# A four-layer graph network on one core: ranks' loads put first, edge marks and turned x made in mid pass, node phases in runs of 1, 1, 2 and 4 tiles

**Profiler page.** The page is one execution under the profiler, slowest core; times in us unless marked ns, Lnnn a source line. Parts: engine busy times, 40 slices in busy tenths (PEclk is TensorE's granted clock), DMA queues, the critical chain, the costliest instruction groups (busy, mean ns, idle before and its releaser), DMA issues. The chain is left out here.

```text
span 5191.1 us, 85531 instructions
## 1 busy us (share of the span) xinstructions
PE 3706.3 (71%) x19356; PEld 2738.9 (53%) x19357; DVE 3476.6 (67%) x7037; ACT 1537.4 (30%) x3649; POOL 3844.1 (74%) x4217
## 2 busy tenths in 40 slices
PE   5677677766666666664888888877764787778784
PEld 3554444453444444443666666656653566666662
DVE  6565422246888888864777777779976566666665
ACT  0000000033333333351222222248873222222225
POOL 6777777747777777767777777769977777777773
PEclk7555655578888888885555555569987777777776
DMA  9921222215555555535666666659994667767762
GB/s 285 307 53 52 59 53 53 53 50 156 171 167 173 167 171 166 171 101 138 174 173 173 173 173 174 174 171 309 319 294 135 209 212 216 217 211 212 218 209 69
DMA packets 747370, 877.74 MB, mean 169 GB/s; under 512 B 211429, under 2 KB 496368, under 8 KB 747188
## 3 DMA queue, kind: packets, MB, share of 16 engines
q1 hardware_dynamic: 428788, 385.87, 24.9%
q0 software_dynamic: 142752, 319.89, 22.7%
q10 hardware_dynamic: 175648, 170.18, 9.7%
HBM read 568.59 MB, written 306.99 MB: 169 GB/s over the span
## 5 line engine op out<-in xcount | busy, mean ns | idle before, releaser
L623 POOL DMA_INDIRECT L_gath<-in_x,src x832 | 790.8, 950 | 266.5 <-issue 224.1
L623 POOL DMA_INDIRECT L_gath<-tab,src x832 | 795.3, 956 | 256.7 <-issue 245.8
L623 POOL DMA_INDIRECT L2a_gath<-tab_h,src x832 | 790.0, 949 | 253.9 <-issue 252.9
L623 POOL DMA_INDIRECT L_gath<-tab_kv,src x832 | 789.2, 949 | 254.2 <-issue 227.3
L690 PE MATMUL L_pW<-L_pick,L_gath 128*128 128x128 f32 x1664 | 603.0, 474 | 257.1 <-DMA L_gath<-in_x,src 160.4
L690 PEld LDWEIGHTS L_pW<-L_pick,L_gath 128*128 128x128 f32 x1664 | 408.6, 302 | 502.3 <-issue 249.3
L720 DVE TENSOR_TENSOR f_sums<-f_sums,L_pW 128x512 f32 x208 | 143.2, 688 | 541.5 <-PE L_pW L690 541.3
L984 PE MATMUL L_pM<-L_hid,w_W 128*128 128x512 f32 x416 | 296.1, 801 | 180.6 <-DVE L_acc L1022 179.4
L1123 PEld LDWEIGHTS L2a_pZ<-w_M,L2a_hid 64*128 64x128 f32 x1664 | 370.1, 325 | 79.5 <-issue 79.5
L1123 PE MATMUL L2a_pZ<-w_M,L2a_hid 64*128 64x1 f32 x1664 | 387.7, 351 | 0.0
L999 DVE SCALAR_TENSOR_TENSOR L_sent<-b_W1w,L_weight,L_gath 128x128 f32<-128x128 f32 x832 | 236.5, 346 | 191.3 <-DMA L_gath<-tab,src 190.1
(11 more groups left out here) (331 smaller groups left out, 8116.1 us busy)
## 6 DMA issues: line engine op xcount, KB each, us to landing
L_seed<-seed SPq DMA_DIRECT2D x416, 256.0 KB, 4.9
run<-L_back ACTq DMA_DIRECT2D x208, 264.0 KB
seed<-L_zeros SPq DMA_DIRECT2D x52, 1024.0 KB
run<-L_back ACTq DMA_DIRECT2D x208, 256.0 KB, 4.6
sent<-L2a_gath ACTq DMA_DIRECT2D x208, 256.0 KB, 3.0
L_sent<-sent SPq DMA_DIRECT2D x208, 256.0 KB, 4.3
run<-L_back SPq DMA_DIRECT2D x208, 256.0 KB, 4.6
L2a_seed<-seed SPq DMA_DIRECT2D x208, 128.0 KB, 2.3
```

The source lines that it names most:

```text
L623: gp.indirect_dma_start(out=gath[k][:, t, :], out_offset=None, in_=table, in_offset=bass.IndirectOffsetOnAxis(ap=g["src"][:, tile:tile + 1 ...
```

**Timings so far.**

| what | value |
|---|---|
| time, median of 3 runs | 5183.84 us (5182.78 to 5195.24) |
| profiled execution, its own time | 5192.85 us |
| its span in the profile | 5191.1 us |
| GpSimd (POOL) busy | 3844.1 us, 74% of the span |
| TensorE (PE) busy | 3706.3 us, 71% |
| VectorE (DVE) busy | 3476.6 us, 67% |
| POOL instructions in 20 to 40, 40 to 60, 60 to 80 us | 13, 8, 17 |
| granted clock of TensorE in 300 to 500 us | 0.50 |
| DMA share in 100 to 220 us, and in 300 to 900 us | 1.07, and 0.20 to 0.21 |

**Reference program.**

```python
edge_index = jnp.stack([src, dst])
x = _layernorm(x + _L0(x, edge_index, weight))       # layer 0
x = _layernorm(x + _L1(x, edge_weight, src, dst, ...))  # message MLP, segment_max, update MLP
x = _layernorm(x + _L2(x, edge_index, ...))          # gated graph convolution
x = _layernorm(x + _L3(x, edge_index, ...))          # attention over incoming edges

def _L0(x, edge_index, weight):
    msgs = x[src]
    agg_sum = jax.ops.segment_sum(msgs, dst, num_segments=n)
    agg_mean = agg_sum / jnp.maximum(counts, 1.0)[:, None]
    h = jnp.concatenate([x, agg_mean], axis=-1)
    return h @ weight
```

**Patch.** The first edge pass: the order of the loads on SyncE's queue puts the two inputs of the ranks and the lane-wise destinations ahead of those of the edge marks. The edge marks are made by VectorE after the first stretch behind the half of the pass, and stored after the zero fills of `seed`. The transposes of x are made three runs at a time at the start of each stretch of the second half, in buffers that the ranks have used. The four window offsets of a batch are loaded into registers together, before the wait for the gathered rows. The node phases of layers 0 to 2 are cut at the tiles in `NODE_RUNS`, 15 runs instead of 13, and layer 0 loads the registers of a run at once into windows that all have their own place.

```diff
--- before.py
+++ after.py
+def values(nc, eng, line, most):
+
+    return nc.values_load_multi_w_load_instructions(line, engines=[eng.engine], min_val=0, max_val=most)[1]
...
+    def sync_src(self, sp):
+        sp.dma_start(self.g["src"][:, :], self.d["src"]).then_inc(self.s_src, 16)
+
     def sync_first(self, sp):
         d, chunk = self.d, lambda a: a.rearrange("(p i) -> p i", p=P)
-        sp.dma_start(self.g["src"][:, :], d["src"]).then_inc(self.s_src, 16)
...
         sp.wait_ge(self.s_mask, 2)
-        sp.dma_start(chunk(g["fresh"]), self.far[0][:, :]).then_inc(self.s_w, 16)
+        sp.dma_start(chunk(g["fresh"]), self.far[0][:, :]).then_inc(self.s_marks, 16)
...
     def sync_last(self, sp):
-        sp.wait_ge(self.s_w, 16 * (len(self.loads) + 9))
+        sp.wait_ge(self.s_w, 16 * len(self.loads))
+        sp.wait_ge(self.s_marks, 16 * 9)
...
-    def tensor_first(self, pe, pX):
+    def turn_x(self, pe, pX, n):
         g = self.g
-        pe.wait_ge(self.s_id, 2)
         pe.wait_ge(self.s_x, 16)
-        for n in range(NB):
-            room(pe, self.s_tc, n, 2)
-            for t in tiles_of(n):
-                m = pe.transpose(pX[n % 2][:, cols(t - n * BT)], g["x"][:, t, :], g["ident"][:, :])
-            m.then_inc(self.s_tp, 1)
-        pe.wait_ge(self.s_tc, NB)
+        room(pe, self.s_tc, n, 2)
+        for t in tiles_of(n):
+            m = pe.transpose(pX[n % 2][:, cols(t - n * BT)], g["x"][:, t, :], g["ident"][:, :])
+        m.then_inc(self.s_tp, 1)
...
-        pX = [ph.ps("pX"), pW[1]]
+        pX = ph.ps("pX")
...
-            setup.sync_first(sp)
+            setup.sync_src(sp)
             ranks.sync_first(sp)
             beside.sync_before(sp)
+            setup.sync_first(sp)
             ranks.sync_lines(sp)
+            pipeline(sp, BATCHES, DEEP, [(0, beside.sync_stage(sp))])
             setup.sync_rows(sp)
-            pipeline(sp, BATCHES, DEEP, [(0, beside.sync_stage(sp))])
             beside.sync_after(sp)
             beside.all_filled(sp)
             setup.sync_last(sp)
...
             ranks.tensor_first(pe, beside.tri, beside.s_tri, setup.s_id, pR, pW[0])
-            setup.tensor_first(pe, pX)
-
             def into_ranks(n, k, r):
                 need(pe, s_pick, n)
                 room(pe, s_add, n, 2)
                 pe.matmul(pW[k % 2][:, :], beside.nought[:, :], nought_row, start=True, stop=False, skip_group_check=True)
+                at = values(nc, pe, ranks.tile_off[0:1, bass.ds(n * BT, BT)], BE - P)
                 landed(pe, s_gath, k, r, BT)
                 for t in range(BT):
-                    at = pe.value_load(ranks.tile_off[0:1, bass.ds(n * BT + t, 1)], min_val=0, max_val=BE - P) if t else 0
-                    m = pe.matmul(pW[k % 2][:, bass.ds(at, P)], gath[k][:, t, :], pick[k % SLOTS][:, t, :], start=False, stop=t == BT - 1, skip_group_check=True)
+                    m = pe.matmul(pW[k % 2][:, bass.ds(at[t], P)], gath[k][:, t, :], pick[k % SLOTS][:, t, :], start=False, stop=t == BT - 1, skip_group_check=True)
                 m.then_inc(s_turn, 1)
...
-            pe.wait_ge(setup.s_w, 16 * (len(setup.loads) + 9))
+            pe.wait_ge(setup.s_w, 16 * len(setup.loads))
             for first, end, parts in stretches:
                 for n in parts:
+                    setup.turn_x(pe, pR, n)
+                for n in parts:
+                    need(pe, setup.s_tc, n)
                     room(pe, s_added, n, 1)
                     for t in tiles_of(n):
-                        m = pe.matmul(pX[0][:, cols(t - n * BT)], g["xT"][:, cols(t)], g["w"]["W0x"][:, :], start=True, stop=True)
+                        m = pe.matmul(pX[:, cols(t - n * BT)], g["xT"][:, cols(t)], g["w"]["W0x"][:, :], start=True, stop=True)
                     m.then_inc(s_own, 1)
                 pipeline(pe, end, DEEP, [(0, into_ranks)], first=first)
...
-            setup.vector_first(v)
...
                 pipeline(v, end, DEEP, [(0, marks), (1, add)], first=first)
+                if first == half:
+                    setup.vector_first(v)
 
         @block.scalar
         def _(act):
-            setup.scalar_first(act, pX)
+            setup.scalar_first(act, pR)
...
-def fetch_rows(gp, index, table, got, s_got, s_go):
-    for n in range(NB):
-        for tile in tiles_of(n):
-            gp.indirect_dma_start(out=got[:, tile, :], out_offset=None, in_=table,
-                                  in_offset=bass.IndirectOffsetOnAxis(ap=index[:, tile:tile + 1], axis=0)).then_inc(s_got[n], 16)
...
-        win, s_win = slot("win", [P, BT, P]), ph.sem("win")
+        win, s_win = ph.sb("win", [P, NT, P]), ph.sem("win")
...
-    s_got = ph.slot_sems("got", NB)
-    s_own = ph.slot_sems("own", NB if layer == 2 else 0)
+    s_got = ph.slot_sems("got", RUNS)
+    s_own = ph.slot_sems("own", RUNS if layer == 2 else 0)
     s_scat, s_tout = (ph.slot_sems(n, COMBS) for n in ("scat", "tout"))
     block = ph.block()
     own_rows = g["xT"].rearrange("p (t f) -> p t f", f=D)
-    banks = lambda n: -(-len(tiles_of(n)) // per)
-    bank_at = lambda n: n * ring
+    tiles = lambda n: range(NODE_RUNS[n], NODE_RUNS[n + 1])
+    head = lambda n: NODE_RUNS[n]
+    count = lambda n: NODE_RUNS[n + 1] - NODE_RUNS[n]
...
+        for n in range(RUNS if layer else 0):
+            for tile in tiles(n):
+                gp.indirect_dma_start(out=got[:, tile, :], out_offset=None, in_=table,
+                                      in_offset=bass.IndirectOffsetOnAxis(ap=index[:, tile:tile + 1], axis=0)).then_inc(s_got[n], 16)
...
-                room(v, s_turn, n, NSLOTS)
-                for t in range(m):
-                    at = v.value_load(g["node_base"][0:1, n * BT + t:n * BT + t + 1], min_val=0, max_val=NP - 1)
-                    ins = v.tensor_copy(win[k][:, t, :], g["sums"][:, bass.ds(at, P)])
+                at = values(nc, v, g["node_base"][0:1, span(n)], NP - 1)
+                for j, tile in enumerate(tiles(n)):
+                    ins = v.tensor_copy(win[:, tile, :], g["sums"][:, bass.ds(at[j], P)])
                 ins.then_inc(s_win, 1)
...
-        steps(NB, NSLOTS, {0: [(0, prep), (2, gather_up), (3, turned)],
+        steps(RUNS, NSLOTS, {0: [(0, prep), (2, gather_up), (3, turned)],
...
+NODE_RUNS = [0, 1, 2, *range(4, NT, BT), NT]
...
```

More of the change, by code:

```diff
@@ L241, in __init__ @@
         (self.s_src, self.s_dst, self.s_w, self.s_x, self.s_same, self.s_id, self.s_mask, self.s_tp, self.s_tc, self.s_link,
-         self.s_rim, self.s_open) = (ph.sem(n) for n in ("src", "dst", "w", "x", "same", "id", "mask", "tp", "tc", "slink", "rim", "open"))
+         self.s_rim, self.s_open, self.s_marks) = (ph.sem(n) for n in ("src", "dst", "w", "x", "same", "id", "mask", "tp", "tc", "slink", "rim", "open", "marks"))
         w, wide = g["w"], g["wide"]
@@ L285, in sync_rows @@
         sp.wait_ge(self.s_mask, 2)
-        sp.dma_start(chunk(g["fresh"]), self.far[0][:, :]).then_inc(self.s_w, 16)
+        sp.dma_start(chunk(g["fresh"]), self.far[0][:, :]).then_inc(self.s_marks, 16)
         sp.wait_ge(self.s_mask, 3)
-        sp.dma_start(chunk(g["ends"]), self.far[1][:, :]).then_inc(self.s_w, 16)
+        sp.dma_start(chunk(g["ends"]), self.far[1][:, :]).then_inc(self.s_marks, 16)
         sp.wait_ge(self.s_mask, 4)
-        sp.dma_start(chunk(g["low"]), self.low[:, :]).then_inc(self.s_w, 16)
-        sp.dma_start(chunk(g["low8"]), self.low8[:, :]).then_inc(self.s_w, 16)
+        sp.dma_start(chunk(g["low"]), self.low[:, :]).then_inc(self.s_marks, 16)
+        sp.dma_start(chunk(g["low8"]), self.low8[:, :]).then_inc(self.s_marks, 16)
         for j in range(2):
             sp.wait_ge(self.s_mask, 5 + j)
-            sp.dma_start(chunk(g["dst2"][j, :]), self.halves[j][:, :]).then_inc(self.s_w, 16)
+            sp.dma_start(chunk(g["dst2"][j, :]), self.halves[j][:, :]).then_inc(self.s_marks, 16)
         sp.wait_ge(self.s_open, 1)
-        sp.dma_start(g["open"].rearrange("(a j) t -> a j t", a=1), self.opens[:, :, :]).then_inc(self.s_w, 16)
+        sp.dma_start(g["open"].rearrange("(a j) t -> a j t", a=1), self.opens[:, :, :]).then_inc(self.s_marks, 16)
         whole = TILES // P
-        sp.dma_start(g["head_of"][:, 0:whole], d["dst_lane"][0:1, 0:whole * P].rearrange("a (c p) -> p (a c)", p=P), allow_slow_non_contiguous=True).then_inc(self.s_w, 16)
-        sp.dma_start(g["head_of"][0:TILES - whole * P, whole:whole + 1], d["dst_lane"][0:1, whole * P:TILES].rearrange("a p -> p a"), allow_slow_non_contiguous=True).then_inc(self.s_w, 16)
+        sp.dma_start(g["head_of"][:, 0:whole], d["dst_lane"][0:1, 0:whole * P].rearrange("a (c p) -> p (a c)", p=P), allow_slow_non_contiguous=True).then_inc(self.s_marks, 16)
+        sp.dma_start(g["head_of"][0:TILES - whole * P, whole:whole + 1], d["dst_lane"][0:1, whole * P:TILES].rearrange("a p -> p a"), allow_slow_non_contiguous=True).then_inc(self.s_marks, 16)
         sp.wait_ge(self.s_same, 16)
     def sync_last(self, sp):
```

(80 more changed lines are left out.)

**Predicted.** GpSimd's issue of indirect transfers was taken to set the time in most stretches. Gains of 10 us (first pass), 19 (first node phase) and 1 (tail) sum to 30 us, giving 5,154 us, range 5,140 to 5,167.

**Effect.** About level: a run takes 0.31% less time than it did.

The changed kernel takes 5171.21 us (median of 20 runs, 5161.04 to 5179.31) against 5185.60 us of before in the same runs (5182.75 to 5195.44): a ratio of 0.9969, with a 95% interval of 0.9963 to 0.9976. That is 14.4 us less, where 31.6 us under those 5185.60 us had been forecast (30 by the sum, from 5183.84). The profiled execution of the changed kernel took 5168.4 us by its own time, with a span of 5166.7 us. The median and the profiled pair differ, since the profiled execution of before, 5192.85 us, lay above its median.

What follows compares the result with a forecast made beforehand.

Steps and rivals of the forecast that it cites:

- the first pass: First edge pass: GpSimd gathers about 1.25 us apart set the time; earlier first matmul, at about 35 us, gains 10 us.
- the first node phase: Node phase of layer 0: first scatter sooner and scatters lasting 72 us instead of 75, together 19 us gained.
- the tail: End of the first edge pass: a shorter tail, 1 us gained.
- The marks: First edge pass: moved marks, 12 us of VectorE, and short TensorE bursts behind an eight-deep ring, booked as no loss.
- Its first half: First node phase: a first run of one tile meets five short or faster steps, so first scatter 16 us sooner.
- One term under it: First node phase, VectorE's window copies: four register loads at once save about 1.5 us in a run of four.
- The step that failed: First node phase: from the fourth run GpSimd at 1.29 us a tile is the limit; scatters last 72 us, not 75.
- the 59.4 us of these waits: Scatters' waits for ScalarE's tables: 44 us stand before the first scatter of the first node phase.
- The two further steps: Node phases: two more runs cost nothing in the sum; two more steps per phase appear only in the slower case.
- The second and third node phase: Layers 1 and 2: fetches stand ahead of the scatters on GpSimd, so smaller runs change nothing and two more cost nothing.
- The way to the other side: Bursts at the half and two more steps per node phase reach the path, zero fills take the early start: 5,190 us; slower 0.02.

**Why the prediction was wrong: the first pass was right, the first node phase gave nothing.**

The kernel became 14.4 us faster where some 30 had been forecast. In the traces the first edge pass gave its share, and the first node phase nothing: there GpSimd does not set the pace, but a closed chain of ScalarE and TensorE that takes 6.17 us for a run of four tiles, where GpSimd needs 5.16, and two more runs are two more turns of that chain.

**The first pass was right, and in the traces it is the whole gain.** The forecast was that GpSimd makes a gather each 1.25 us, that it lost 11 us early because the first batch was consumed only after its ring of 32 gathers was full, that the first matmul would come at about 35 us, and that 10 us would be gained and 1 in the tail, from the last gather to the first window copy of the node phase. Measured: that matmul starts at 34.44 us instead of 53.93, the one long wait of GpSimd for TensorE, 10.85 us, is gone, the last gather's row ends 12.4 us sooner, at 1047.4 us (in the traces of three other kernels with this same first pass at 1048.0, 1049.2 and 1050.2, so 9.6 us sooner at the least), and the tail is 1.5 us shorter. Together 13.9 us, of the 14.4 us by which the medians differ (ratio 0.9969, 0.9963 to 0.9976). With the changed first pass alone, and the old node phases, the kernel was 10.9 us faster than before by the ratio (0.9979, 0.9970 to 0.9988); so by the times some microseconds of the gain may still lie elsewhere. With the loads back in their old order and the rest as changed, GpSimd waited once for 4.16 us, where the kernel before waited 10.85: about 4 us are the order's, and most of the rest must come from moving the marks and the transposes, which no run put back alone. The marks, 12 us of VectorE moved to the middle of the pass, and the transposes cost nothing, as was said: after the first gather no gap before one is over 0.6 us in the whole pass. By the Trainium skill, "Perfetto Trace Analysis", section "DMA Instruction — SWDGE (GPSIMD)", the row of such a transfer ends when its descriptors are written and not when the data has landed; the trace agrees, the row of the last gather of the changed kernel ends at 1047.4 us, and the matmuls that wait for its data start at 1050.20.

**The first node phase was wrong by its whole size: 19 us less were booked, and in the two profiled executions it took 1.5 us more.** Its first half was right: the first scatter was to come 16 us sooner, and it came 35.1 - 18.7 = 16.4 us sooner after the first window copy. (One term under it was too large: loading four registers at once was to save about 1.5 us in a run of four, and it saves 0.9.) The step that failed is the next one, "From the fourth run on GpSimd at 1.29 us a tile is the limit; scatters last 72 us instead of 75". They last 92.9 us. GpSimd was not the limit, before or after: it waited for ScalarE's tables in each run. The prediction had split the 59.4 us of these waits and set aside the 44 us ahead of the first scatter; the other 15 us, between the scatters of this same phase, it did not use. The two further steps that 15 runs need it priced at nothing in its sum. Here is a step of the changed kernel in the timeline, from one normalisation of ScalarE (line 1621) to the next (N_pX are TensorE's transposes of the normalised x, N_pY the result, N_pT the tables, and N_comb ScalarE's copies of the tables, which the scatters wait for):

```profile
...
1099.17 1.64 ACT L1621 ACTIVATE x<-N_y,N_off,N_inv 128x128 f32<-128x128 f32 x4
...
1100.86 0.66 PE L1748 MATMUL N_pX<-ident,x 128*128 128x128 f32 x4 [2.00 <-ACT x L1621]
...
1101.35 1.06 PE L1737 MATMUL N_pY<-N_aT,N_agg 128*128 128x128 f32 x8
...
1102.25 1.89 PE L1759 MATMUL N_pT<-w_W,xT_early 128*128 128x256 f32 x8
...
1103.31 0.60 ACT L1896 ACTIVATE N_comb<-N_pT 128x512 f32<-128x512 f32 x1 [2.03 <-PE N_pT L1759]
...
1104.18 0.60 ACT L1896 ACTIVATE N_comb<-N_pT 128x512 f32<-128x512 f32 x1 [0.27 <-PE N_pT L1759]
...
1104.67 0.59 ACT L1885 ACTIVATE xT_early<-N_pX 128x512 f32<-128x512 f32 x1
1105.15 0.30 ACT L1615 ACTIVATE N_std<-N_mv,N_eps 128x4 f32<-128x4 f32 x1
1105.34 1.64 ACT L1621 ACTIVATE x<-N_y,N_off,N_inv 128x128 f32<-128x128 f32 x4
...
1105.64 0.98 POOL L1687 DMA_INDIRECT seed<-N_comb,first  x1 [1.33 <-ACT N_comb L1896]
...
```

The chain is closed. The transposes of TensorE wait for the normalisation of the step before, the result and the tables stand behind them in TensorE's order (1100.86, 1101.35, 1102.25), ScalarE's table copies wait 2.03 us for the tables (1103.31), and its copy of xT, the root and the next normalisation stand behind those. From 1099.17 to 1105.34 these are 6.17 us, and four scatters at 1.29 us take 5.16; GpSimd waits 1.33 us, its usual gap of 0.30 and the 1.0 us that are left. The same step stood in the trace of the kernel before, where seven steps in a row last 6.17 us and GpSimd waits for the same copies:

```profile
...
1109.92 1.64 ACT L1620 ACTIVATE x<-N_y,N_off,N_inv 128x128 f32<-128x128 f32 x4
1110.23 0.98 POOL L1681 DMA_INDIRECT seed<-N_comb,first  x1 [1.14 <-ACT N_comb L1890]
...
1116.09 1.64 ACT L1620 ACTIVATE x<-N_y,N_off,N_inv 128x128 f32<-128x128 f32 x4
1116.40 0.98 POOL L1681 DMA_INDIRECT seed<-N_comb,first  x1 [1.28 <-ACT N_comb L1890]
...
```

VectorE's waits for registers, 0.51 us each, looked like the price of a step, since they stand in the rows. In the steps ahead of the first table they were: in the kernel before TensorE waited there for VectorE's window copies,

```profile
...
1090.54 2.08 PE L1710 MATMUL N_pA<-w_W0a,N_win 128*128 128x128 f32 x8 [2.37 <-DVE N_win L1781]
...
```

and with 13 runs and the registers of a run loaded together the first scatter came 28.3 us after the first window copy instead of 35.1. From the first table on they were slack beside the chain: the steps of that kernel at full clock last 6.17 us as well. Cutting the chain shows that it is the limit: with TensorE's table matmuls put ahead of its other stages, and nothing else altered, a step lasts 5.24 us at full clock, and GpSimd waits for no table from the fourth run on: only then is it the limit that the prediction took it for. The scatters last 75.0 us, the first node phase takes 92.3 us instead of 111.6 (before 110.1), and the kernel took 5160.4 us, ratio 0.9943 (0.9929 to 0.9956) against 0.9969 (0.9963 to 0.9976). Of the 19.3 us in the traces some 6.6 are the clock's, of which more below.

**Why the earlier scatters were given back.** A pipeline of 13 runs with its last stage five steps behind has 18 steps, one of 15 runs has 20. Only the steps in which small runs pass are short; the two more stand at full length. With 13 runs and everything else as changed, the first scatter came 9.6 us later and the scatters then lasted 15.8 us less, the first node phase took 105.4 us, and the time had a ratio of 0.9965 (0.9952 to 0.9979), not to be told from 0.9969. So the small runs cost about what they gain. In these two traces they cost 6 us more, but about half of that is the clock: two steps were slowed by it with 13 runs, four with 15. Loading a run's registers at once gives about 5 us (110.1 to 105.4), as far as two traces with different clocks tell.

**The other part of the longer scatters is TensorE's clock.** Four of the steps with full runs last 7.82 or 7.85 us instead of 6.17 in the changed kernel's trace, where the kernel before had its seven of 6.17 in a row. In them TensorE's part of the chain runs wholly or partly at the lower of its two levels, 1.2 GHz instead of 2.4: the transposes take 0.95 us instead of 0.66, the result 1.92 instead of 1.06, the tables 2.48 instead of 1.89:

```profile
...
1093.04 0.95 PE L1748 MATMUL N_pX<-ident,x 128*128 128x128 f32 x4 [0.99 <-ACT x L1621]
...
1093.79 1.92 PE L1737 MATMUL N_pY<-N_aT,N_agg 128*128 128x128 f32 x8
...
1095.49 2.48 PE L1759 MATMUL N_pT<-w_W,xT_early 128*128 128x256 f32 x8
...
```

```profile
...
1094.00:1104.00 10.00, 8.01 (x45) 7.25 (x45) 6.13 (x30) 4.47 (x10) 5.66 (x6) 0.87 0.21 66
1104.00:1114.00 10.00, 6.01 (x43) 5.42 (x42) 5.05 (x30) 7.15 (x17) 6.12 (x7) 0.99 0.31 94
1114.00:1124.00 10.00, 8.00 (x44) 7.17 (x43) 5.37 (x27) 4.33 (x10) 5.50 (x7) 0.84 0.21 66
...
```

The columns of the last three rows are the span, the busy us of PE, PEld, DVE, ACT and POOL, the granted clock, the DMA share and GB/s. In the stretches with such steps the granted clock is 0.87 and 0.84, in the one between them 0.99. In each step TensorE had been idle behind ScalarE, 0.99 us before the transposes at 1093.04 and 2.00 us before those at 1100.86; the longer wait stood in a step at full clock. The drops do not come from the small runs: with the old node phases behind the new first pass two steps of 7.8 us appear too, and the phase takes 111.9 us. Whether the new first pass bears on them is not shown; of the kernel before there is one trace. 4 x 1.65 = 6.6 us in this execution are a part of the 17.9 that the scatters last longer, beside the two steps more, some 12 us at 6.17 each. What makes the clock fall in one execution and not in another was not tried, and how it spreads over the 20 runs stays open. The three bursts of the slow step last 0.95 + 1.92 + 2.48 = 5.35 us, 1.74 us more than the 0.66 + 1.06 + 1.89 of the step at full clock. By the Trainium skill, "TensorE: Matmul & The Clock Gate", section "HAM oscillation — how this bites in real kernels", a matmul kernel that waits for DMA between its groups of matmuls is throttled again after each wait, and what that adds is half of the time at the lower level. These rows bear out the first in part: here the waits are for ScalarE, and the clock fell after some of them and not after others. By the second, 2.7 us would be added if all of the 5.35 us ran at the lower level, an estimate from that page; the trace has the 1.74, which fits bursts that were slow in part.

**The second and third node phase were right.** Smaller runs were to change nothing there, since all fetches stand ahead of the scatters on GpSimd. They take 144.6 and 125.0 us instead of 145.5 and 126.5, which is no more than the unchanged second pass differs by (2.8 us).

**The way to the other side**, at 5,190 us, had three parts. One came true in the first node phase: the two more steps are on the path there, some 12 us, and with the 6.6 us of the clock they took back the gain of the early scatter. The other two, bursts of marks and transposes that come onto the path and an early start lost to the zero fills, did not show: the DMA share was 1.10 from 20 to 40 us with the fills there, and GpSimd made 17 gathers in these 20 us, as many as at its full pace.

**What to carry to other kernels.**

Before a wait is booked as gain, look for who takes over: add up one step of the pipeline from one row to the same row of the next step, across the engines, and compare it with the step of the engine that is thought to be the limit; here 6.17 us of ScalarE and TensorE stood beside 5.16 us of GpSimd, and the waits of GpSimd between the scatters, 15 us in sum, were in the trace of the kernel before. Smaller first runs bring the first result sooner, but each run more is one more step at full length for a phase that is limited per step. In a chain like this one, try the stage whose input is ready ahead of the stages that wait in an engine's order: here that one line gave 13.5 us, nearly as much as the whole rest of the change.

**What the runs showed that was not expected.**

Loading the four window offsets together, ahead of the wait for the gathered rows, shortens a batch's eight matmuls, for which the prediction booked nothing. In the pass this is off the path; only the last batch is on it, and there it is 1.3 of the 1.5 us by which the tail is shorter (3.41 to 2.07 us). The rows of TensorE's groups from 100 to 1000 us, before and then after:

```profile
...
L690 PE MATMUL L_pW<-L_pick,L_gath 128*128 128x128 f32 x1474 | 533.8, 474 | 224.9 <-DMA L_gath<-in_x,src 143.9 <-issue 61.6
...
```

```profile
...
L694 PE MATMUL L_pW<-L_pick,L_gath 128*128 128x128 f32 x1444 | 363.2, 431 | 397.7 <-DMA L_gath<-in_x,src 377.6 <-issue 20.1
...
```

Before, the eight matmuls of a batch near the end of the pass took 3.42 us from first to last with their loads between them; after, 2.07 us, at the lower clock level both times:

```profile
...
1056.52 3.42 PE L690 MATMUL L_pW<-L_pick,L_gath 128*128 128x128 f32 x8 [1.25 <-DMA L_gath<-in_x,src]
...
```

```profile
...
1044.04 2.07 PE L694 MATMUL L_pW<-L_pick,L_gath 128*128 128x128 f32 x8 [2.85 <-DMA L_gath<-in_x,src]
...
```

The wait for gathers rose from 143.9 to 377.6 us in that stretch, which is the slack that TensorE now has; the time of the pass stayed GpSimd's. On VectorE, four registers loaded together cost a gap of 1.44 us and one alone 0.51: per run 2.08 us of window copies with their gap, against 4 x (0.51 + 0.23) = 2.96.
